# ScalarE takes the maximum off one bank of scores between the two exponents in narrow slots, and narrow products move behind the transposes

## The diff under test

In narrow slots VectorE subtracts the maximum from three of the four banks. ScalarE does the fourth with two activations (Identity, with the negated maximum as bias), placed between the two exponents of the slot before. VectorE's maximum is now negated, and its subtraction is an addition. ScalarE's copy of the narrow product, which came ahead of the exponents, now follows them. TensorE's narrow products (`apply_probs8`) follow the scores and the transposes instead of going ahead of them, and the ring gives out its places in that order.

```diff
@@ ring places
-        if n - 2 in NARROW_NO:
-            place(("heads8", n - 2))
         if n - 1 in QUAD:
             place(("turned", n - 1, 0))
             place(("turned", n - 1, 1))
+        if n - 2 in NARROW_NO:
+            place(("heads8", n - 2))
@@ ScalarE
-            def exponents(n):
+            def shift_last(n):
+
+                k = QUAD_NO[n]
+                act.wait_ge(top_ready, k + 1)
+                if k >= 2:
+                    act.wait_ge(turned_ready, k - 1)
+                for b in range(NB):
+                    last = nc.scalar.activation(shifted[k % 2][:, 3 * NB + b, :], ps[:, SCORE + 3, b * P:(b + 1) * P], ACT.Identity,
+                                                bias=top[k % 2][:, 3 * NB + b:3 * NB + b + 1])
+                last.then_inc(last_shifted_ready, 1)
+
+            def exponents(n, half):
                 k, i = QUAD_NO[n], QUAD[n][0]
-                act.wait_ge(turned_ready, k + 1)
-                if k >= 2:
-
-                    act.wait_ge(heads_ready, k - 1)
-                for half in range(2):
-                    nc.scalar.activation(probsT[k % 2][:, :, HALF * half:HALF * half + HALF],
...
+                if half == 0:
+                    act.wait_ge(turned_ready, k + 1)
+                    if k >= 2:
+
+                        act.wait_ge(heads_ready, k - 1)
+                nc.scalar.activation(probsT[k % 2][:, :, HALF * half:HALF * half + HALF],
...
             for n in range(START, END):
+                if n - 1 in QUAD:
+                    exponents(n - 1, 0)
+                if n in NARROW_NO:
+                    shift_last(n)
+                if n - 1 in QUAD:
+                    exponents(n - 1, 1)
                 if n - 2 in NARROW_NO:
                     copy_heads8(n - 2)
-                if n - 1 in QUAD:
-                    exponents(n - 1)
@@ VectorE
                 nc.vector.tensor_reduce(top[k % 2][:].rearrange("p (h b) -> p h b", b=NB), score_blocks(), AX.X,
-                                        ALU.max).then_inc(top_ready, 1)
+                                        ALU.max, negate=True).then_inc(top_ready, 1)
...
-                nc.vector.tensor_tensor(shifted[k % 2][:].rearrange("p (h b) m -> p h b m", b=NB), score_blocks(),
-                                        top[k % 2][:].rearrange("p (h b) -> p h b", b=NB).unsqueeze(3)
-                                        .to_broadcast([P, 4, NB, P]), ALU.subtract).then_inc(shifted_ready, 1)
+
+                banks = 3 if n in NARROW_NO else 4
+                nc.vector.tensor_tensor(shifted[k % 2][:, 0:banks * NB, :].rearrange("p (h b) m -> p h b m", b=NB),
+                                        score_blocks()[:, 0:banks],
+                                        top[k % 2][:, 0:banks * NB].rearrange("p (h b) -> p h b", b=NB).unsqueeze(3)
+                                        .to_broadcast([P, banks, NB, P]), ALU.add).then_inc(shifted_ready, 1)
@@ TensorE, scores(n)
                     pe.wait_ge(shifted_ready, k)
+                    if n - 1 in NARROW_NO:
+                        pe.wait_ge(last_shifted_ready, NARROW_NO[n - 1] + 1)
@@ TensorE, turn(n)
                 pe.wait_ge(shifted_ready, k + 1)
+                if n in NARROW_NO:
+                    pe.wait_ge(last_shifted_ready, NARROW_NO[n] + 1)
@@ TensorE, order of a slot
                 if n - 2 in WIDE_NO:
                     apply_probs(n - 2)
-                if n - 2 in NARROW_NO:
-                    apply_probs8(n - 2)
                 if n in QUAD:
                     scores(n)
                 if n - 1 in QUAD:
                     turn(n - 1)
+                if n - 2 in NARROW_NO:
+                    apply_probs8(n - 2)
```

More of the change, by code:

```diff
@@ L398, in build @@
         shifted_ready = sem("shifted_ready")
+        last_shifted_ready = sem("last_shifted_ready")
         turned_ready = sem("turned_ready")
@@ L622, in copy_heads8 @@
                 nc.scalar.copy(heads8[k % 2][:], ring(("heads8", n))[:, 0:W]).then_inc(heads8_copied, 1)
-            def exponents(n):
-                k, i = QUAD_NO[n], QUAD[n][0]
-                act.wait_ge(turned_ready, k + 1)
-                if k >= 2:
-                    act.wait_ge(heads_ready, k - 1)
-                for half in range(2):
-                    nc.scalar.activation(probsT[k % 2][:, :, HALF * half:HALF * half + HALF],
-                                         ring(("turned", n, half)).rearrange("p (j n) -> p j n", n=HALF), ACT.Exp,
-                                         scale=float(HEAD[layer_of(i)]) ** -0.5).then_inc(probs_ready, 1)
+            def shift_last(n):
[8 more added lines that the diff above has]
+            def exponents(n, half):
+                k, i = QUAD_NO[n], QUAD[n][0]
+                if half == 0:
[3 more added lines that the diff above has]
+                nc.scalar.activation(probsT[k % 2][:, :, HALF * half:HALF * half + HALF],
+                                     ring(("turned", n, half)).rearrange("p (j n) -> p j n", n=HALF), ACT.Exp,
+                                     scale=float(HEAD[layer_of(i)]) ** -0.5).then_inc(probs_ready, 1)
             def wait_oT(e):
```

## What the kernel has to compute

```python
def _attn(q, k, v):                       # 16 heads, HD = 8 or 64
    scores = jnp.einsum('bhnd,bhmd->bhnm', q, k) * HD ** (-0.5)
    p = jax.nn.softmax(scores, axis=-1)
    o = jnp.einsum('bhnm,bhmd->bhnd', p, v)
    return o.transpose(0, 2, 1, 3).reshape(o.shape[0], o.shape[2], D)
```

## Baseline

| what | value |
|---|---|
| time, median of 3 (lowest to highest) | 801.52 us (799.15 to 801.85) |
| profiled execution: time / span | 798.32 us / 796.5 us |
| mean granted TensorE clock | 0.998 |
| busy share PE / DVE / ACT / POOL | 91% / 63% / 53% / 43% |
| subtraction L823, whole kernel | 128 of 1224 ns, 156.7 us |
| maximum L814, whole kernel | 128 of 1224 ns, 156.6 us |
| narrow scores L956, matmuls | 1024 (64 slots of 16) |

### Its profile

How to read it: one execution, slowest core, us unless ns; L and a number is a source line. 1 busy time by engine, 2 the same in 40 slices (tenths; PEclk the granted TensorE clock), 3 DMA queues, 4 the chain that set the end, 5 groups by cost and what they waited for, 6 DMA issues and landing times.

```text
span 796.5 us, 23985 instructions
## 1 busy us (share of the span) xinstructions
PE 722.5 (91%) x10024; PEld 590.4 (74%) x10024; DVE 505.5 (63%) x884; ACT 420.5 (53%) x828; POOL 342.4 (43%) x565
## 2 busy tenths in 40 slices
PE   5998988899989899899999999999999989888875
PEld 4776666687778778787878888888888877666664
DVE  4699887675765765656535445546445568889761
ACT  2455666556444444546465454445456457455663
POOL 5245335988877877856502201101102314523311
PEclk9999999999999999999999999999999999999999
DMA  8320000000000020000002000000000000000000
GB/s 323 150 105 5 3 2 2 2 2 2 2 1 3 2 107 2 2 2 2 3 9 99 2 2 2 2 2 2 2 2 1 2 2 2 2 2 2 9 8 14
DMA packets 5673, 17.70 MB, mean 22 GB/s; under 512 B 1472, under 2 KB 3776, under 8 KB 4800
## 3 DMA queue, kind: packets, MB, share of 16 engines
q1 hardware_dynamic: 5568, 16.18, 5.5%
HBM read 15.65 MB, written 0.52 MB: 20 GB/s over the span
## 4 chain that ended last, share of the span: by engine, by line
PE 76%; DVE 10%; ACT 5%; issue 4%; POOL 3%; DMA 0%; ACTq 0%; POOLq 0%; DVEq 0%
PE ps L988 9%; PE ps L1157 8%; PE ps L1100 8%; PE ps L1012 7%; PE ps L1136 7%; PE ps L1101 7%; PE ps L956 5%; PE ps L1036 5%; DVE top L814 4%; PE ps L974 4%; DVE shifted L823 4%; PE ps L965 4%; PE ps L1049 3%; PE ps L1000 2%; PE ps L1120 2%
## 5 line engine op out<-in xcount | busy, mean ns | idle before, releaser
L631 ACT ACTIVATE probsT<-ps 128x512 f32<-128x512 f32 x256 | 139.0, 594 | 270.2 <-PE ps L1012 270.1
L814 DVE TENSOR_REDUCE top<-ps 128x8 f32<-128x1024 f32 x128 | 156.6, 1224 | 45.0 <-PE ps L956 26.7
L823 DVE TENSOR_TENSOR shifted<-ps,top 128x1024 f32<-128x1024 f32 x128 | 156.7, 1224 | 4.4
L517 POOL TENSOR_TENSOR var_eps<-mean_var,epsilon 128x2 f32<-128x2 f32 x48 | 9.5, 199 | 268.8 <-DVE mean_var L773 268.8
L572 POOL TENSOR_TENSOR qk<-unrotated,small_sb 128x512 f32<-128x512 f32 x64 | 80.5, 1279 | 45.4 <-ACT unrotated L704 45.3
L988 PEld LDWEIGHTS ps<-v,probsT 128*64 128x64 f32 x2048 | 65.9, 137 | 38.1 <-DVE by_cos L860 16.0
L988 PE MATMUL ps<-v,probsT 128*64 128x65 f32 x2048 | 73.8, 224 | 20.1 <-DVE by_cos L860 10.1
L1012 PE MATMUL ps<-small_sb,shifted 64*128 64x64 f32 x2048 | 90.2, 228 | 0.6
L888 DVE TENSOR_TENSOR xs<-ps,xs 128x256 f32<-128x256 f32 x48 | 20.4, 424 | 104.7 <-PE ps L1157 86.6
L1012 PEld LDWEIGHTS ps<-small_sb,shifted 64*128 64x128 f32 x2048 | 76.1, 140 | 12.7 <-issue 1.6
L587 POOL TENSOR_SCALAR unrotated<-k,small_sb,zero 128x256 f32<-128x256 f32 x64 | 34.8, 561 | 107.9 <-ACT k L721 107.9
(11 more groups left out here) (108 smaller groups left out, 1317.7 us busy)
## 6 DMA issues: line engine op xcount, KB each, us to landing
wide_w<-weights_dram SPq DMA_DIRECT2D x4, 2048.0 KB, 8.2
w_sb<-weights_dram SPq DMA_DIRECT2D x3, 512.0 KB, 11.9
wide_w<-mod_w_dram SPq DMA_DIRECT2D x1, 1408.0 KB, 10.2
small_sb<-small_dram SPq DMA_DIRECT2D x1, 1233.5 KB, 7.2
w_sb<-weights_dram SPq DMA_DIRECT2D x4, 256.0 KB, 11.0
w_sb<-weights_dram SPq DMA_DIRECT2D x1, 768.0 KB, 13.4
xs<-x_dram SPq DMA_DIRECT2D x4, 128.0 KB, 3.1
out_dram<-xs SPq DMA_DIRECT2D x4, 128.0 KB, 1.8
```

The source lines that it names most:

```text
L631: nc.scalar.activation(probsT[k % 2][:, :, HALF * half:HALF * half + HALF], ring(("turned", n, half)).rearrange("p (j n) -> p j n", n=HALF ...
L814: nc.vector.tensor_reduce(top[k % 2][:].rearrange("p (h b) -> p h b", b=NB), score_blocks(), AX.X, ALU.max).then_inc(top_ready, 1)
L823: nc.vector.tensor_tensor(shifted[k % 2][:].rearrange("p (h b) m -> p h b m", b=NB), score_blocks(), top[k % 2][:].rearrange("p (h b) -> p ...
```

## Timing with the edit

The kernel now needs 7.2% more time.

The changed kernel takes 857.15 us (median of 4, 852.75 to 862.25) against 800.34 us (median of 4, 798.12 to 801.85): a ratio of 1.0716, 95% interval 1.0667 to 1.0766. It is 7.2% slower. The profiled execution took 862.25 us with a mean granted TensorE clock of 0.948, against 798.32 us and 0.998 before.

A forecast was written before the change was run, and what follows sets the result against it. The prediction took a closed loop through two engines, about 3.3 us per narrow slot, as the bound. A new loop through ScalarE's copy adds 50 us and TensorE's work behind the turn 10 us: 860 us expected, range 838 to 876 us.

The forecast's parts named there:

- What bounds the slot: Plain narrow slot before the change: a closed loop of scores, maximum and VectorE's subtraction, about 3.3 us, bounds it, not TensorE.
- The first loop: Narrow slot's scores, maximum and subtraction up to the next scores: falls from about 3.3 to 3.0 us by itself.
- The second loop: Narrow slot through ScalarE's subtraction, second exponent, copy and turn: 4.1 to 4.2 us, 50 us over some 60 slots.
- The work behind the turn: TensorE's v, output projection and MLP parts in narrow slots: no longer fill VectorE's time, adding 10 us.
- The clock: TensorE's granted clock in narrow slots: the prediction gave no term for it.
- The other side: Narrow slots: copy's wait hidden behind TensorE's other work, 0.3 us saved in each of 60, 784 us; faster given 0.04.

## Afterwards

### Why the prediction was right

**The main cause.** ScalarE's copy of the narrow product stands behind its subtraction of the last bank, which waits for the maximum of the very slot; and TensorE turns that copy in the same slot ahead of the next scores. The loop from one slot's scores to the next thus runs through scores, maximum, ScalarE's subtraction, second exponent, copy and turn, and takes 3.91 us at full clock where it took 3.33. With the copy alone moved ahead of ScalarE's subtraction the kernel took 820.31 us, not 857.15: 37 of the 57 us hang on that one place, what the clock costs there included. TensorE's wait for the copy was 59.5 us in all in the changed kernel and 18.9 us with the copy moved. The place among ScalarE's steps matters in the old order too: with copy and products back in their old places and only the subtraction split, the kernel took 842.08 us, because there the next products wait for the second exponent, which stands behind that subtraction. With the new order and no subtraction on ScalarE it took 813.86 us.

**What bounds the slot** (foreseen: a closed loop through VectorE's maximum and subtraction of 3.3 us, not TensorE's 91% busy time). Right: the undisturbed slots before repeat every 3.33 us, and the changed kernel's loss of 57 us came while TensorE's busy share fell from 91% to 87%.

**The first loop becomes shorter** (foreseen: 3.0 us a slot, with VectorE's part at 0.92 and ScalarE's at 0.81 us). Nearly: VectorE took 0.96 and ScalarE 0.62 us, and with the copy out of the way one slot in four did reach 3.07 us. The others took 3.31, 3.49 and 4.42 us (3.33, 3.33 and 4.09 before), so this gain is never seen as a faster kernel: 820.31 us even then.

**The second loop** (foreseen: 4.1 to 4.2 us a slot, 50 us in all). The mechanism was right and its size too large: 3.91 us. ScalarE's subtraction was priced by two 128x128 activations that took 0.81 us, but those had a scale from SBUF beside the bias; with a bias alone two take 0.62 us, and the exponent starts 0.52 us after the start of the first. That is the term that was sized wrong; start to start, the 3.91 us are 0.79 to the maximum, 1.26 to the subtraction, 0.52 to the second exponent, 0.47 to the copy, 0.53 to the turn and 0.34 to the next scores. By that slot 0.58 us times 60 slots is 35 us, not 50. The Trainium skill, page "ScalarE: Activation LUTs", section "What ACT_TABLE_LOAD costs", says that each operand that is a 128x1 pointer adds about 93 ns to an activation and that neighbours overlap by about as much; the trace agrees, with 0.19 us between the two pairs, and with 364 ns for one activation of the cheaper kind where two take 0.62 us.

**The work behind the turn** (foreseen: 10 us more). Right in size, in part for another reason. A slot with v (the four matmuls that project the values) behind the turn takes 4.36 us instead of 3.91, the one with the output projection 4.46 (4.09 before). But the slot after that takes 4.33 us with no such work of TensorE: the output projection now ends right ahead of its scores, so VectorE's addition of it and the statistics (0.42 and 0.49 us) come first, and the maximum starts 1.25 us after the scores instead of 0.79. This path the prediction did not name. At full clock the four slots of one attention of one pair take 17.05 us against 14.09, 0.74 us a slot; over 60 slots that is an estimate of 44 us, 9 more than the 35 of the loop. The kernel with extra transposes in TensorE's wait (847.98 us), in which the clock is nearly back, exceeds the one before by 46 to 48 us.

**The clock** (foreseen: nothing). This is the step that the prediction left out. With the new waits the granted clock in the narrow stretches fell from 1.00 to 0.84 and 0.92 in the profiled execution, the slowest of four, and 16 score matmuls, which are part of the loop, took 1.24 instead of 0.73 us where it was at 1.2 GHz. With eight extra transposes in TensorE's wait in 29 of the 64 narrow slots the clock was at 0.98 and 0.99 there, and the kernel took 847.98 us: some 9 us of the loss came this way. The Trainium skill, page "TensorE: Matmul & The Clock Gate", section "What's actually happening", has the throttled clock as the default that activity releases; by that rule filling a wait with useless work can pay, and the trace agrees.

**The sum.** 860 us was foreseen and 857.15 us measured, but the nearness owes something to luck: two errors cancel, 15 us too many for the loop and 9 us too few for the clock, and a part of the 10 us beside the loop came by VectorE's late maximum, which was not foreseen.

**The other side** (foreseen as the strongest rival: the copy's wait is hidden behind TensorE's other work, 784 us). It did not happen. In three of the four kinds of slot TensorE waits 1.25 to 2.06 us for the copy between its other work and the turn, and even with the copy moved ahead the kernel stayed 2.4% slower than before.

**What stays open.** With the copy moved, some 19 us of loss remain. The new order without any subtraction on ScalarE costs 12 to 14 us (813.86 us), the late maximum, with the copy moved, costs 0.42 us in one slot of four (3.49 against 3.07 us), and v was seen waiting 0.51 us for the second exponent; how the 19 us divide between such waits and the shift of the copy was not tried. Nor was a kernel in which TensorE turns the copy only behind the next scores.

### What to carry to other kernels

Before a step is put into an engine's list, ask what stands behind it there and who waits for that ahead of the loop's next round: a step that waits late makes everything behind it late, even when it is short and the engine is half idle (ScalarE was busy 53% of the time). A loop that closes every 3.3 us is shortened only if every path through it is shortened, and the new one has to be summed edge by edge, handovers included. When a new wait falls on TensorE, read the granted clock as well: matmuls inside the loop may become slower by the wait itself.

### What the runs showed of the hardware that was not expected

- The granted clock fell to 0.84 in the first narrow stretch although no wait for the copy was longer than 2.1 us. With 1.09 us of useless transposes in the wait of 29 of the 64 narrow slots it was 0.98 there.
- Waits of like length were followed by either level: after one of 2.05 us the 16 score matmuls took 1.24 us, after one of 2.06 us they took 0.73.
- The level was not the same from one execution to the next: the changed kernel took 852.75 us at a mean of 0.976 and 862.25 us at 0.948.
- ScalarE and VectorE read neighbouring PSUM banks at the same time without any delay that the trace shows. VectorE's 768 elements and ScalarE's two activations took 0.96 and 0.62 us when they began together, in a plain narrow slot, and the same where ScalarE began only after VectorE had ended, in a slot beside an MLP of the same execution:

```profile
805.87 0.96 DVE L841 TENSOR_TENSOR shifted<-ps,top 128x768 f32<-128x768 f32 x1
...
806.99 0.62 ACT L632 ACTIVATE shifted<-ps,top 128x128 f32<-128x128 f32 x2
```

- From 1024 elements in 1.224 us and 768 in 0.96 us, an estimate is 1.03 us per 1000 elements and a fixed 0.17 us, so that a quarter less data saved 22% of the time.
